# GpSimd's additions begin elsewhere, two copies move to ScalarE, probabilities are transposed, and three unread products stand ahead of the first router scores

### What does this kernel compute?

```python
def _L0_cond_ref(y, zX, zY, zR, dx, dy):
    ...
    lap_x = (yp_x[:, :, :-2] - 2.0 * y + yp_x[:, :, 2:]) / (dx * dx)
    ...
    lap_y = (yp_y[:, :-2, :] - 2.0 * y + yp_y[:, 2:, :]) / (dy * dy)
    du_dt = zX[:, :, None] * lap_x + zY[:, :, None] * lap_y + zR[:, :, None] * y * (1.0 - y)

# _L0_ffn_ref: top-2 of 8 experts
    router_logits = x @ w_gate.T
    ...
    hmid = jax.nn.gelu(jnp.einsum('th,eih->tei', x, w_fc), approximate=False)
    y = jnp.einsum('tei,ehi->teh', hmid, w_proj)
    out = jnp.einsum('teh,te->th', y, gates)

# _L1_cond_ref and _L1_ffn_ref
    y = jnp.einsum('bnh,boh->bno', x, W) + b[:, None, :]
    ...
    xn = (flat - mu) * jax.lax.rsqrt(var + 1e-05) * ln_scale + ln_bias
    x_attn = xn @ attn_w.T + attn_b + flat
    ...
    h = jax.nn.gelu(jnp.einsum('mend,edh->menh', xe, w1) + b1[None, :, None, :], approximate=False)
    eo = jnp.einsum('menh,ehd->mend', h, w2) + b2[None, :, None, :]
    out = jax.nn.gelu(eo @ next_w.T + next_b, approximate=False)

# _L2_ffn_ref
    scores = jnp.einsum('ntd,de->nte', x, gate_w)
    probs = jax.nn.softmax(scores, axis=-1)
    probs = jnp.transpose(probs, (0, 2, 1))

    x = x + _L0_ffn_ref(_L0_cond_ref(x, ...), ...)
    x = x + _L1_ffn_ref(_L1_cond_ref(x, ...), ...)
    x = x + _L2_ffn_ref(_L2_cond_ref(x, ...), ...)
    x = x + _L3_ffn_ref(_L3_cond_ref(x, ...), ...)
```

### What was edited?

At the beginning VectorE takes over two of the four weight subtractions (one behind the reaction, one behind the gating), and GpSimd does the other two after the gating. The loads of the input are 7 instead of 13 for a pair, in another order. TensorE runs three products whose result nothing reads once VectorE has got to the fifth count of the reaction. The first hidden products no longer wait for VectorE's setup. In the loop, GpSimd's `xu` addition begins when the gates are ready and the sums of pair l are done, ahead of the lower parts of `y`, and its `tsum` addition follows those. The copies to `xr` and `pt` are ScalarE's, and the probabilities are turned by transposes instead of a product with the identity.

```diff
-        sel24f = hid0[0:3 * E, :, :].rearrange("p a n -> p (a n)")
...
+        sel24f = x2tok[0:3 * E, :]
...
-        X_IN = 16 * (3 * KD * Q + 1)
+        X_IN = 16 * (3 * KD + 1)
...
-            sp.dma_start(idx[:], t["itok_B_0_7"].rearrange("(o n) -> o n", o=1)).then_inc(idx_in, 16)
...
-                for q in range(Q):
-                    for k in range(KD):
-                        for dst, d0, t0, tn in ((xc, 1, 0, S + 2), (xu, 0, 1, S), (xd, 2, 1, S)):
-                            sp.dma_start(dst[:, k, q, :],
-                                         t["xp"][k * P + d0:k * P + d0 + P, bass.ds(n + NP * q, 1), t0:t0 + tn]
-                                         .rearrange("p o n -> p (o n)")).then_inc(x_in, 16)
+                xp = t["xp"].rearrange("d (q n) s -> d q n s", q=Q)
                 sp.dma_start(z[:, :, :].rearrange("p a q -> p (a q)"),
                              t["cond"][bass.ds(n, 1), :].to_broadcast([P, 3 * Q])).then_inc(x_in, 16)
+                for dst, d0, t0, tn in ((xu, 0, 1, S), (xd, 2, 1, S), (xc, 1, 0, S + 2)):
+                    for k in range(KD):
+                        sp.dma_start(dst[:, k, :, :],
+                                     xp[k * P + d0:k * P + d0 + P, :, bass.ds(n, 1), t0:t0 + tn]
+                                     .rearrange("p q o n -> p q (o n)")).then_inc(x_in, 16)
...
                 if is_first(n):
                     load_x(n)
+                    sp.dma_start(idx[:], t["itok_B_0_7"].rearrange("(o n) -> o n", o=1)).then_inc(idx_in, 16)
...
         def _(pool):
-            for i, (raw, parts) in enumerate(split_weights):
-                pool.wait_ge(ws_hi, i + 1)
-                nc.gpsimd.tensor_tensor(parts[:, 1, :], raw[:], parts[:, 0, :].bitcast(F32), ALU.subtract).then_inc(ws_lo, 1)
+
+            def split_late():
+                for i, (raw, parts) in enumerate(split_weights[2:]):
+                    pool.wait_ge(ws_hi, i + 3)
+                    nc.gpsimd.tensor_tensor(parts[:, 1, :], raw[:], parts[:, 0, :].bitcast(F32), ALU.subtract).then_inc(ws_late, 1)
 
             def body(l, j, n):
                 if n is not None:
 
                     pool.wait_ge(dm_ready, n + 1)
                     nc.gpsimd.tensor_tensor(small[:, 1, :], euler[:, 0:TILES], small[:, 0, :], ALU.pow).then_inc(ex_ready, 1)
+                if n is not None and not is_last(n):
+                    pool.wait_ge(gp_ready, n + 1)
+                    if l is not None:
+                        pool.wait_ge(x2_ready, KD * l + KD)
+                    pool.wait_ge(x_in, X_IN * n + 2 * X_IN)
+                    nc.gpsimd.tensor_tensor(xu[:], xu[:], xd[:], ALU.add).then_inc(sums, 1)
                 if j is not None:
 
                     for o in range(KD):
                         pool.wait_ge(y_ready, 4 * j + 2 * o + 2)
                         nc.gpsimd.tensor_tensor(y_part[:, 1, o, :], y[:, o, :], y_part[:, 0, o, :].bitcast(F32), ALU.subtract).then_inc(lo_ready, 1)
+                if n is not None and not is_last(n):
+                    nc.gpsimd.tensor_tensor(tsum[:], xc[:, :, :, 0:S], xc[:, :, :, 2:S + 2], ALU.add).then_inc(sums, 1)
+                if is_first(n):
+                    split_late()
                 if l is not None:
                     pool.wait_ge(sd_ready, l + 1)
                     nc.gpsimd.tensor_tensor(all_of(pe_), euler[:], all_of(sc), ALU.pow).then_inc(se_ready, 1)
                 if j is not None:
                     pool.wait_ge(var_ready, j + 1)
                     nc.gpsimd.tensor_tensor(rstd[:], var[:], neghalf[:], ALU.pow).then_inc(rstd_ready, 1)
-                if n is not None and not is_last(n):
-
-                    pool.wait_ge(x_in, X_IN * n + 2 * X_IN)
-                    nc.gpsimd.tensor_tensor(xu[:], xu[:], xd[:], ALU.add).then_inc(sums, 1)
-                    nc.gpsimd.tensor_tensor(tsum[:], xc[:, :, :, 0:S], xc[:, :, :, 2:S + 2], ALU.add).then_inc(sums, 1)
...
                     if j is not None:
                         upper_part(j, e - 2)
+                        if e == 2:
+                            if l is not None:
+                                act.wait_ge(x2_ready, KD * l + KD)
+                            nc.scalar.copy(xr[:], x1[:]).then_inc(xr_ready, 1)
...
+                if l is not None:
+                    act.wait_ge(pt_done, l + 1)
+                    if not is_first(l):
+                        act.wait_ge(pt_free, 16 * l)
+                    nc.scalar.copy(pt[:], bank[6][0:E, :]).then_inc(pt_ready, 1)
                 for e in range(5, E):
                     if n is not None:
                         hidden0(n, e)
...
+            def split_early(i):
+                raw, parts = split_weights[i]
+                dve.wait_ge(ws_hi, i + 1)
+                nc.vector.tensor_tensor(parts[:, 1, :], raw[:], parts[:, 0, :].bitcast(F32), ALU.subtract).then_inc(ws_lo, 1)
+
...
-                nc.vector.memset(pt[:], 0.0).then_inc(pt_free, 16)
...
                 if is_first(n):
                     for piece in range(HC):
                         reaction(n, piece)
+                    split_early(0)
                     setup()
                 if n is not None:
                     gating(n)
+                if is_first(n):
+                    split_early(1)
                 if l is not None:
+                    dve.wait_ge(xr_ready, l + 1)
...
-                    if l is not None:
-                        dve.wait_ge(x2_ready, KD * l + KD)
-                    nc.vector.tensor_copy(xr[:], x1[:])
...
-                    dve.wait_ge(pt_done, l + 1)
-                    dve.wait_ge(pt_free, 16 * l + 16)
-                    nc.vector.tensor_copy(pt[:], bank[6][0:E, :]).then_inc(pt_ready, 1)
...
                     dve.wait_ge(yres_ready, n + 1)
+                    if j is not None:
+                        dve.wait_ge(xr_ready, j + 1)
...
             def body(l, j, n):
+                if is_first(n):
+                    pe.wait_ge(lap, 5)
+                    for _ in range(3):
+                        mm(bank[7][:], ones[:], attn_raw[:], True, True)
                 if n is not None:
...
                     if is_first(n):
-                        pe.wait_ge(setup_v, 6)
-                        pe.wait_ge(setup_p, 1)
-                        pe.wait_ge(ws_lo, 2)
+                        pe.wait_ge(ws_lo, 1)
                     pe.wait_ge(du_ready, PARTS * n + 3)
                     hidden0(n, 0)
                     hidden0(n, 1)
...
+                if is_first(n):
+                    pe.wait_ge(setup_v, 6)
+                    pe.wait_ge(setup_p, 1)
+                    pe.wait_ge(ws_lo, 2)
                 if n is not None:
                     pe.wait_ge(gp_ready, n + 1)
...
                     for i in range(TILES):
-                        m = mm(bank[6][0:E, i * P:(i + 1) * P], sc[:, i, :], ident[:], True, True)
+                        m = nc.tensor.transpose(bank[6][0:E, i * P:(i + 1) * P], sc[:, i, :], ident[:])
                     m.then_inc(pt_done, 1)
...
                     if is_first(j):
-                        pe.wait_ge(ws_lo, len(split_weights))
+                        pe.wait_ge(ws_late, 2)
```

More of the change, by code:

```diff
@@ L175, in layers_0_and_1 @@
         x2tok = sb("x2tok", [P, TILES * D])
+        sel24f = x2tok[0:3 * E, :]
         carrier = sb("carrier", [P, 1])
         consts_in = sem("consts_in")
+        ws_late = sem("ws_late")
         idx_in = sem("idx_in")
@@ L221, in layers_0_and_1 @@
         rdiag_ready = sem("rdiag_ready")
+        xr_ready = sem("xr_ready")
         rb_done = sem("rb_done")
@@ L336, in _ @@
             schedule(sp, body)
-            sp.wait_ge(pt_free, 16 * NP + 16)
+            sp.wait_ge(pt_free, 16 * NP)
             sp.wait_ge(x2_stored, 16 * NP)
```

### What does the profiler show before the change?

How to read it: one execution, slowest core, us unless ns; L and a number is a source line. 1 busy time by engine, 2 the same in 40 slices (tenths; PEclk the granted TensorE clock), 3 DMA queues, 4 the chain that set the end, 5 groups by cost and what they waited for, 6 DMA issues and landing times. The chain is left out here.

```text
span 1385.1 us, 18985 instructions
## 1 busy us (share of the span) xinstructions
PE 1202.6 (87%) x6034; PEld 928.1 (67%) x6034; DVE 979.5 (71%) x1885; ACT 628.3 (45%) x1136; POOL 326.5 (24%) x282
## 2 busy tenths in 40 slices
PE   0989999999999999878369889999974999999995
PEld 0656767676767576646137778888873787788873
DVE  6778696969696777443595965555544689999885
ACT  2124444343525344433174445555552566665552
POOL 3120413232131403030304343333312111111000
PEclk9999999999999999968658999999997999999997
DMA  4321222121212020200203201111015122222100
GB/s 134 122 62 61 61 77 61 55 82 46 79 59 76 22 70 17 76 16 0 88 0 123 92 31 61 62 61 58 4 24 136 51 57 76 79 83 83 35 16 31
DMA packets 55592, 84.08 MB, mean 61 GB/s; under 512 B 13004, under 2 KB 45788, under 8 KB 51188
## 3 DMA queue, kind: packets, MB, share of 16 engines
q1 hardware_dynamic: 48608, 75.12, 17.2%
q10 hardware_dynamic: 6932, 8.30, 1.8%
HBM read 74.75 MB, written 8.65 MB: 60 GB/s over the span
## 5 line engine op out<-in xcount | busy, mean ns | idle before, releaser
L1462 DVE TENSOR_TENSOR hid_lo<-hid,hid_hi 128x512 fp32r<-128x512 f32 x128 | 94.4, 742 | 99.1 <-ACT hid_hi L1373 98.8
L1372 ACT ACTIVATE hid<-bank 128x512 f32<-128x512 f32 x128 | 76.5, 597 | 129.7 <-PE bank L1298 129.7
L1315 PE MATMUL bank<-w2hi,hid_hi 128*128 128x256 f32 x512 | 130.0, 286 | 4.3 <-ACT hid_hi L1373 4.3
L1957 PE MATMUL bank<-hc_part,taps 128*128 128x512 f32 x504 | 132.5, 407 | 0.0
L1315 PE MATMUL bank<-w2lo,hid_hi 128*128 128x256 f32 x512 | 128.5, 284 | 0.0
L413 ACT ACTIVATE hid<-bank 128x512 f32<-128x512 f32 x64 | 38.2, 596 | 189.8 <-PE bank L747 186.6
L747 PE MATMUL bank<-hg_part,wproj 128*128 128x512 f32 x384 | 114.5, 433 | 8.2 <-DVE hg_part L586 4.3
L1957 PEld LDWEIGHTS bank<-hc_part,taps 128*128 128x128 f32 x504 | 93.6, 191 | 23.3 <-issue 3.2
L1315 PEld LDWEIGHTS bank<-w2hi,hid_hi 128*128 128x128 f32 x512 | 98.0, 191 | 15.3 <-ACT hid_hi L1373 7.6
L747 PE MATMUL bank<-du_part,wfc 128*128 128x512 f32 x384 | 105.8, 417 | 0.3 <-DVE mean_r L603 0.3
L747 PE MATMUL bank<-xa_part,w 128*128 128x512 f32 x384 | 100.9, 402 | 4.5 <-DVE xa_part L723 4.2
(11 more groups left out here) (262 smaller groups left out, 2661.5 us busy)
## 6 DMA issues: line engine op xcount, KB each, us to landing
w1raw<-in_L_ffn_w SPq DMA_DIRECT2D x8, 1024.0 KB, 5.8
w2raw<-in_L_ffn_w SPq DMA_DIRECT2D x8, 1024.0 KB, 4.7
w1e<-in_L_ffn_w SPq DMA_DIRECT2D x8, 1024.0 KB, 4.9
w2e<-in_L_ffn_w SPq DMA_DIRECT2D x8, 1024.0 KB, 4.8
places_b<-places SPq DMA_DIRECT2D x32, 256.0 KB, 4.7
xc<-in_xp SPq DMA_DIRECT2D x32, 129.0 KB, 2.2
xu<-in_xp SPq DMA_DIRECT2D x32, 128.0 KB, 2.3
xd<-in_xp SPq DMA_DIRECT2D x32, 128.0 KB, 2.2
```

The costliest lines, as they stand in the source:

```text
L1315: nc.tensor.matmul(sums_of(place, i), hid_hi[:, g % 2, i * P:(i + 1) * P], wpart[:, c, :], start=c == 0 and i % 2 == 0 and wpart is w2hi, ...
L1372: nc.scalar.activation(hid[:, g % 2, :], bank[g % 2][:], ACT.Gelu_apprx_tanh)
L1462: nc.vector.tensor_tensor(hid_lo[:, g % 2, :], hid[:, g % 2, :], hid_hi[:, g % 2, :].bitcast(F32), ALU.subtract).then_inc(lo_ready, 1)
L1957: return nc.tensor.matmul(out, lhsT, rhs, start=start, stop=stop)
```

### What were the times without the change?

| | |
|---|---|
| time, median of 3 | 1396.43 us (1392.96 to 1398.16) |
| time of the profiled execution | 1386.95 us |
| its span | 1385.1 us |
| PE, PEld, DVE, ACT, POOL busy in the span | 87%, 67%, 71%, 45%, 24% |
| PE busy, 0 to 42 us | 9.46 us of 42.00 |
| PE busy, 280 to 370 us (about one round) | 86.50 us of 90.00 |
| DVE, ACT, POOL busy, 280 to 370 us | 66.76, 39.99, 23.38 us |
| L369 and L370 on POOL in one round | 2.40 and 2.34 us |

### What did the forecast say?

VectorE's reaction chain was taken to bound the beginning and TensorE the loop (85 to 86 us busy in each 90). Net 6 us plus 13 us made 19 us, so 1378 us, with 1367 to 1391 as the range.

### Did it help?

The edit saved 2.4% of the run time.

The changed kernel takes 1362.66 us (median of 4 runs, 1361.46 to 1365.29), against 1397.22 us for the kernel before, timed beside it (median of 4, 1392.96 to 1398.16). The ratio is 0.9761, with a 95% interval of 0.9735 to 0.9787: 34.6 us faster. The forecast was 1378 us, with 1367 to 1391 as the range. The profiled execution took 1361.46 us, with a span of 1359.6 us.

A forecast was written before the change was run, and what follows sets the result against it.

The forecast's parts named there:

- The beginning: Before the loop: 8.9 us and some 2 us more off VectorE's reaction, less 4.8 us for two subtractions; net 6 us.
- The loop: Layers over eight token batches: 2.2 us less in each of some six rounds, 13 us, from additions, transposes and copies.
- The additions: In the loop: GpSimd's two additions, moved off the diagonal's scaling into the gating's end, free about 1.4 us a round.
- the two waits that the forecast had counted: In a loop round: TensorE waits 0.95 us for the diagonal's scaling, and about 0.6 us more behind it.
- Transposes and copies: In a loop round: transposes halve the identity product's 1.04 us, saving 0.5; copies leaving VectorE give perhaps 0.3.
- Unread products: At the beginning: may hold the scores back about 2 us and return as much through a higher clock.
- The other side: Moved additions delay y's lower parts and scores about 1.5 us a round; beginning's gain eaten too: 1397 us; no separate chance.

### Why was the prediction wrong: right causes, both gains sized too small?

The measured outcome, a kernel of 1362.66 us against 1397.22 us, ratio 0.9761 (0.9735 to 0.9787), has two main causes, both of one kind: GpSimd's long elementwise instructions held VectorE back. In the loop they now run where VectorE waits anyway, and at the beginning VectorE makes the two large lower parts itself. With the two additions alone put back in their old place, the kernel took 1376.4 us, 13.7 us more, and in its profile the sixth pair's copy of `eo` (the output of layer 1's experts) came 12.75 us later, where the first pair's had come 0.19 us later. With the two subtractions alone put back on GpSimd it took 1370.0 us, 7.3 us more, of which its profile shows 4.7 us at the beginning. The forecast named these causes and gave 19 us in all, 1378 us, with 1367 as the lower bound; the time was 4 us below it.

The steps that failed are the sizes of the two terms of that sum. The kernel before took 1390.3 us (17 runs) when it was timed beside the intermediate kernels. With the changes of the beginning alone it took 1380.5 us, 9.8 less, where the forecast had 6. With those of the loop too, but without the unread products, it took 1363.3 us, another 17.2 less, where the forecast had 13; the profiles show 14.8 us of that inside layers 0 and 1. Of the remaining 7.6 us of the 34.6, 7 are the difference between 1397 and 1390 us for the same kernel before, and they stay open.

**The beginning, forecast at 6 us net, measured at 9.8.** It was reckoned from one profile of the kernel before, as 11 us won in the reaction, less 4.8 us for two subtractions on VectorE. For that execution it was right: the first copy of `eo` came 6.3 us earlier (143.70 and 137.38 us). But this beginning is not one length. In a second profile of the same kernel the inputs landed at 16.16 instead of 12.29 us, and the same copy came at 148.71 us, so against it the changed kernel is 11.3 us earlier. GpSimd's subtractions held other steps there, but for about as long (the router's scores began 21.00 us after the reaction's begin, and 20.62 in the first profile): the later landing of the inputs is 3.9 of the 5.0 us between the two. The profile that the sum was read from had taken 1386.95 us, while the runs that the sum was subtracted from had a median of 1396.43: there one could have seen that about 10 us of the kernel before were not in the rows. The second profile showed 5.0 of them at the beginning.

**The loop, forecast at 13 us.** Five rounds fell from 370.98 to 356.18 us, 14.8 us, and the two pairs behind them by another 1.2, 16 in all, against 13; beside the kernel with the beginning alone the changes of the loop are worth 14.8 us by the profiles and 17.2 by the times. In one round with an equal granted clock of 0.98, 74.04 us became 71.36: 2.7 us, against 2.2 forecast. The additions had been put at 1.4 us a round, and this is the term that was off most: with the transposes already in, moving them took five rounds from 368.74 to 356.18 us, 2.5 us each. Counted along TensorE's products from the same `eo` copy, the product with the diagonal came 1.1 us earlier and the next expert's 1.9 us earlier. So the chain behind the collision cost more than the two waits that the forecast had counted: behind the diagonal, VectorE's cast took 1.40 us beside the second addition and 0.43 after the change. Over all eight scalings of the diagonal (the identity times the norm's factor), the view of that source line shows how steady the collision was in the kernel before (ns min/median/max, then who waited for it, us and times):

```profile
L676 DVE TENSOR_TENSOR rdiag<-ident,rstd x8: 692/2862/2884, 97.5 to 609.6; 128x512 f32<-128x512 f32 x8
...
  PE bank L747: 7.7, 7
```

and of the changed kernel:

```profile
L698 DVE TENSOR_TENSOR rdiag<-ident,rstd x8: 691/693/693, 93.8 to 588.0; 128x512 f32<-128x512 f32 x8
...
  PE bank L768: 2.1, 1
```

In the timeline before, six of the eight take 2.86 to 2.88 us and the last two, in rounds in which GpSimd has no additions to make, 0.69 us. The Trainium skill, in "SBUF — State Buffer", section "Who interferes with whom", says that the pair of ports that VectorE and GpSimd share is an exclusive lock, and that a VectorE instruction with two inputs in SBUF (the on-chip memory that the tiles lie in) contends with a GpSimd one that reads SBUF. The traces agree: the diagonal ended 2.2 us late beside an addition of 2.40 us, while VectorE's small reads from PSUM, TensorE's output memory (0.44 us for the copy to `t_all`) kept their length in both kernels, with a GpSimd addition running beside them after the change.

**Transposes and copies, forecast at 0.8 us a round.** The transposes did take 0.60 instead of 1.04 us. The forecast took this as a gain by itself, and with the additions in their old place it isn't one: transposes and copies shortened five rounds from 369.39 to 368.74 us only, and in the round looked at TensorE waited 0.6 us more for VectorE's cast. What they are worth once the collision is gone is not shown apart from the additions. Timed, both together without the moved additions were worth 4.1 us (1380.5 to 1376.4), more than the rounds show; the ranges of the two kernels (1373.69 to 1383.72 and 1375.34 to 1376.88) overlap, so that size stays open.

**Unread products, forecast to cost about 2 us and return it.** Without them the kernel took 1363.3 us, the same. With them the scores took 1.85 instead of 3.58 us and twelve hidden products 4.60 instead of 5.40 us, but TensorE waits for VectorE's subtraction ahead of the hidden products and for the gating behind them, and the gating ended 19.7 us after the reaction's begin with and without them. In the one profile without them layers 0 and 1 ended 3.0 us earlier, so they may even cost a little; that is not settled.

**The other side, 1397 us.** It held that the additions in their new place would delay the lower parts of `y` and the tokens' scores. Counted from the same `eo` copy, TensorE's first gate product behind the scores' softmax came 15.87 us later both before and after. GpSimd's first lower part of `y` did begin 0.5 us later (11.26 against 10.74 us behind that copy), but the second ended at the same point (13.75 and 13.73), so no delay reached TensorE: the first addition ran in VectorE's wait of 3.88 us and the second beside work that reads PSUM.

**What stays open.** The kernel before centred on 1397 us in the 4 runs beside the changed kernel, on 1390 us in 17 runs and again in 7 runs, each beside other kernels. Against 1390 us the saving would be about 27 us, near the 25.5 us between the first two profiles. A beginning that varies can be a part of this spread, as the two profiles suggest, but the collision at the beginning doesn't account for it: with the changes of the beginning alone, and so without a subtraction of GpSimd beside the reaction, the runs still lay between 1373.7 and 1383.7 us. The code behind layers 0 and 1, which nothing changed, takes 734.7 and 737.3 us in two profiles of the kernel before, 731.6 in the changed one and 732.7 to 736.1 in the five kernels between; why was not tried. Whether the 7 loads instead of 13 bring anything stays open too: with the 13 back the kernel took 1364.8 us, 2.1 more, with overlapping ranges, and its profile was no later at the end of layers 0 and 1. The copies on ScalarE were not tried apart from the transposes.

### What carries over to other kernels?

Look for instructions of VectorE whose length differs from that of their own kind (2.88 us against 0.69), and for what GpSimd runs at that moment: the cure is a place in which VectorE waits or reads PSUM, and here the change of place alone was worth 13.7 us of 1376. A saving on TensorE behind such a collision can turn into a wait, as here with the transposes, so take the collision out first. Before a sum is subtracted from a median, compare the profiled execution's own time with that median, and where they differ, ask which stretch of the profile can come out otherwise.

### What did the runs show of the hardware?

- Beside a GpSimd subtraction of 4.6 us a single VectorE step can take as long as that: `L508` had a minimum of 478 and a maximum of 4794 ns. Which step it hits differed between two executions of the same kernel with the order in which the loads landed (inputs at 12.29 and 16.16 us, the cast of the weights at 17.06 and 15.08 us); VectorE's steps lost about as much in both, 10.4 and 10.7 us.
- It works the other way too: GpSimd's first `xu` addition took 4.31 us beside VectorE's subtraction of 2.28 us, and 2.35 us elsewhere.
- A subtraction of 2048 columns takes 2.29 us on VectorE and 4.68 us on GpSimd. With two of them back on GpSimd, VectorE's two steps beside them took 9.79 us instead of 1.41: 8.4 us of VectorE's time, where doing both itself costs it 4.6 us.
- A round of the changed loop takes 70.65 us where TensorE's granted clock stays at 1.00, and 71.36 us where it is 0.98 over the round.
